# First attention: 12 of a unit's 64 score banks copied in 16 bits by the scalar engine and folded by the vector engine

### Which function is being tuned?

```python
q = _heads(x_q @ Wq.T + bq)
k = _heads(x_k @ Wk.T + bk)
v = _heads(x_v @ Wv.T + bv)
scores = jnp.einsum('bhqw,bhkw->bhqk', q, k) / np.sqrt(W).astype(np.float32)
m = mask[:, None, None, :].astype(scores.dtype)
scores = scores - 10000.0 * (1.0 - m)
p = jax.nn.softmax(scores, axis=-1)
h = jnp.einsum('bhqk,bhkw->bhqw', p, v)
```

### What was edited?

For the units after the first, 12 banks (the last of the four key chunks, for three of the four query tiles) go only through the narrow buffer, in two of three of its turns (in the second unit in each turn, until the 12 are used up). The scalar engine copies such a bank to SBUF as bf16 and frees the buffer. When four are there, the vector engine halves them together, 416 to 208, 104, 52 and 26 columns, by element-wise maxima in place, and reduces the 26 left to one. Three sets of four banks are the stage for them. The fold stands up to six ring events behind its last copy. The other 52 banks are reduced as before.

```diff
+MXBUF = 3
+MXCOPIED = 3
...
+        wstage = arena[:, ks_at + QUADS * WK // 2:ks_at + QUADS * WK // 2 + MXBUF * 4 * WCK // 2].bitcast(BF16).rearrange(
+            "p (b j n) -> p b j n", b=MXBUF, j=4)
...
+        COPIED_BANKS = [16 * qt + 12 + j for qt in range(MXCOPIED) for j in range(4)]
+
+        def lay_ring():
+
+            ring, of_unit, t_event, before, slot_used = [], [], {}, [], {}
+            direct = [[i for i in range(UBANKS) if n == 0 or i not in COPIED_BANKS] for n in range(UNITS)]
+            copies = [[] if n == 0 else list(COPIED_BANKS) for n in range(UNITS)]
...
+            def add_max(n, upto):
+
+                while UBANKS - left(n) < upto:
+                    slot = len(ring) % 2
+                    if of_unit and copies[n] and slot and (n == 1 or len(ring) // 2 % 3 != 2):
+                        add_event("copy", n, copies[n].pop(0), 1, slot)
+                    else:
+                        at = direct[n].pop(0)
+                        if slot == 0 and direct[n] and direct[n][0] == at + 1 and UBANKS - left(n) < upto:
+                            direct[n].pop(0)
+                            add_event("max", n, at, 2, slot)
+                        else:
+                            add_event("max", n, at, 1, slot)
...
+        ring, of_unit, t_event, ring_before = lay_ring()
+        copied = [e for e in range(len(ring)) if ring[e][0] == "copy"]
+        nth_copied = {e: i + 1 for i, e in enumerate(copied)}
+        nth_drained = list(itertools.accumulate(e not in nth_copied for e in range(len(ring))))
+        copies_at, fold_after = {}, {}
...
+        for i in range(3, len(copied), 4):
+            at = min(copied[i] + 6, last_of[ring[copied[i]][1]] - 1)
+            while at in nth_copied:
+                at -= 1
+            assert at not in fold_after and at > copied[i]
+            fold_after[at] = i // 4
...
+                def copy_maxima(e):
+
+                    i = nth_copied[e] - 1
+                    act.wait_ge(ring_full, e + 1)
+                    if i >= 4 * MXBUF:
+                        act.wait_ge(copies_folded, i // 4 - MXBUF + 1)
+                    nc.scalar.copy(wstage[:, i // 4 % MXBUF, i % 4, :], ring[e][4][:, 0, 0:WCK]).then_inc(ring_copied, 1)
+
                 for n in range(UNITS):
                     for t in range(WT):
+                        with_scores, behind = copies_at.get((n, t - 1) if t else (n - 1, WT - 1), ([], []))
+                        for e in with_scores:
+                            copy_maxima(e)
                         for half in range(2):
+                            for e in behind if half else ():
+                                copy_maxima(e)
                             k = 2 * (WT * n + t) + half
                             act.wait_ge(wscores, k + 1)
...
+                    last_use = ring_before[e]
+                    if last_use in nth_copied:
+                        pe.wait_ge(ring_copied, nth_copied[last_use])
+                    elif last_use is not None:
+                        pe.wait_ge(ring_free, nth_drained[last_use])
+                    if kind in ("max", "copy"):
...
+                def fold_copies(b):
+
+                    e = copied[4 * b]
+                    n, at = ring[e][1:3]
+                    dve.wait_ge(ring_copied, 4 * b + 4)
+                    z, left = wstage[:, b % MXBUF, :, :], WCK
+                    while left > 26:
+                        left //= 2
+                        step(nc.vector.tensor_tensor(z[:, :, 0:left], z[:, :, 0:left], z[:, :, left:2 * left], ALU.max))
+                    step(nc.vector.tensor_reduce(wmp[:, n % 2, at:at + 4], z[:, :, 0:left], AX.X, ALU.max))
+                    dve.sem_inc(copies_folded, 1)
+
                 for e in range(len(ring)):
-                    drain(e)
-                dve.wait_ge(ring_free, len(ring))
+                    if e not in nth_copied:
+                        drain(e)
+                    if e in fold_after:
+                        fold_copies(fold_after[e])
```

More of the change, by code:

```diff
@@ L11 @@
+import itertools
 import math
@@ L459, in build @@
         ring_free = sem("ring_free")
+        ring_copied = sem("ring_copied")
+        copies_folded = sem("copies_folded")
         wmaxsel_ready = sem("wmaxsel_ready")
@@ L465, in build @@
         wacc_copied = sem("wacc_copied")
-        ring, of_unit, t_event = [], [], {}
         WIDE, NARROW, FIRST = T4[:, 0:2, :], T4[:, 2:3, :], S4[:, 2:4, :]
[L470 to L497, removed]
-        for n in range(UNITS):
[L499 to L505, removed]
@@ L506, in build, with add_event, left, add_lead @@
-        add_event("accT", UNITS - 1, 0, 1, len(ring) % 2)
+        COPIED_BANKS = [16 * qt + 12 + j for qt in range(MXCOPIED) for j in range(4)]
[3 more added lines that the diff above has]
+            copies = [[] if n == 0 else list(COPIED_BANKS) for n in range(UNITS)]
+            def add_event(kind, n, at, banks, slot):
+                before.append(slot_used.get(slot))
+                slot_used[slot] = len(ring)
+                ring.append((kind, n, at, banks, (WIDE, NARROW, FIRST)[slot]))
+            def left(n):
+                return len(direct[n]) + len(copies[n])
+            def add_max(n, upto):
[10 more added lines that the diff above has]
+                            add_event("max", n, at, 1, slot)
+            def add_lead(n):
+                if n + 1 < UNITS:
+                    add_max(n + 1, SETTLE)
+                t_event[n] = len(ring)
+                add_event("maxT", n, 0, 1, len(ring) % 2)
+                if n + 1 < UNITS:
+                    add_max(n + 1, LEAD)
+            for at in range(0, UBANKS, 2):
+                add_event("max", 0, at, 2, at % 4)
+            add_lead(0)
+            of_unit.append(len(ring))
+            for n in range(UNITS):
+                if n:
+                    if n + 1 < UNITS:
+                        add_max(n + 1, LEAD + 6)
+                    add_event("accT", n - 1, 0, 1, len(ring) % 2)
+                if n + 1 < UNITS:
+                    add_max(n + 1, UBANKS)
+                    assert not copies[n + 1]
+                    add_lead(n + 1)
+                of_unit.append(len(ring))
+            add_event("accT", UNITS - 1, 0, 1, len(ring) % 2)
+            return ring, of_unit, t_event, before
@@ new lines, in fills_of @@
+        def fills_of(n, t):
+            first, count = of_unit[n], of_unit[n + 1] - of_unit[n]
+            steps = WT if n + 2 < UNITS else WT - 3
+            start = first + count * min(t, steps) // steps
+            end = first + count * min(t + 1, steps) // steps
+            return start, (start + end) // 2, end
+        ring, of_unit, t_event, ring_before = lay_ring()
+        copied = [e for e in range(len(ring)) if ring[e][0] == "copy"]
+        nth_copied = {e: i + 1 for i, e in enumerate(copied)}
@@ new lines, in build @@
+        nth_drained = list(itertools.accumulate(e not in nth_copied for e in range(len(ring))))
+        copies_at, fold_after = {}, {}
+        for n in range(UNITS):
+            for t in range(WT):
+                start, middle, end = fills_of(n, t)
+                copies_at[n, t] = ([e for e in range(start, middle) if e in nth_copied],
+                                   [e for e in range(middle, end) if e in nth_copied])
+        last_of = {}
+        for e in range(len(ring)):
+            if ring[e][0] == "max":
+                last_of[ring[e][1]] = e
@@ L909, in fill @@
                     kind, n, at, banks, o = ring[e]
-                    if ring_before[e] is not None:
-                        pe.wait_ge(ring_free, ring_before[e] + 1)
-                    if kind == "max":
+                    last_use = ring_before[e]
[4 more added lines that the diff above has]
+                    if kind in ("max", "copy"):
                         pe.wait_ge(wqz_ready, n // 2 + 1)
@@ L933, in wscore @@
                     if t == 0:
-                        pe.wait_ge(ring_free, t_event[n] + 1)
+                        pe.wait_ge(ring_free, nth_drained[t_event[n]])
                     for half in range(2):
@@ L965, in window0 @@
                 for n in range(UNITS):
-                    first, count = of_unit[n], of_unit[n + 1] - of_unit[n]
-                    steps = WT if n + 2 < UNITS else WT - 3
                     for t in range(WT):
-                        start = first + count * min(t, steps) // steps
-                        end = first + count * min(t + 1, steps) // steps
-                        middle = (start + end) // 2
+                        start, middle, end = fills_of(n, t)
                         for e in range(start, middle):
@@ L1401, in drain @@
                         if at + banks == UBANKS:
-                            dve.wait_ge(ring_free, e + 1)
+                            dve.wait_ge(ring_free, nth_drained[e])
                             step(nc.vector.tensor_reduce(wm16.rearrange("p (t j) -> p t j", j=4),
```

(13 more changed lines are left out.)

### What did one profiled run look like?

How to read it: one execution, slowest core, us unless ns; L and a number is a source line. 1 busy time by engine, 2 the same in 40 slices (tenths; PEclk the granted TensorE clock), 3 DMA queues, 4 the chain that set the end, 5 groups by cost and what they waited for, 6 DMA issues and landing times.

```text
span 2056.4 us, 62891 instructions
## 1 busy us (share of the span) xinstructions
PE 1843.0 (90%) x28767; PEld 1095.6 (53%) x28767; DVE 1791.5 (87%) x1815; ACT 1628.3 (79%) x1683; POOL 34.2 (2%) x51
## 2 busy tenths in 40 slices
PE   2778888858879999999999999999999999999986
PEld 1312222225546666666666666666666666666663
DVE  7988888556789999999989999998999999999955
ACT  2846666746669899898989999898999888999960
POOL 1300000000000000000000000000000000000000
PEclk8889999979989999999999999999999999999997
DMA  5000000021000000000000000000000000000000
GB/s 160 1 1 1 1 1 1 1 50 28 20 23 3 2 3 2 3 2 3 3 2 3 3 2 3 2 3 3 3 3 2 2 3 2 3 2 3 3 2 11
DMA packets 12553, 18.79 MB, mean 9 GB/s; under 512 B 5362, under 2 KB 10004, under 8 KB 12156
## 3 DMA queue, kind: packets, MB, share of 16 engines
q1 hardware_dynamic: 11736, 13.89, 2.3%
q10 hardware_dynamic: 548, 0.83, 0.1%
HBM read 14.19 MB, written 0.52 MB: 7 GB/s over the span
## 4 chain that ended last, share of the span: by engine, by line
PE 61%; DVE 23%; ACT 10%; issue 4%; DMA 1%; ACTq 0%; POOL 0%; POOLq 0%; DVEq 0%
PE S L1179 20%; PE A L1196 9%; PE A L1200 7%; PE A L1198 7%; PE A L917 4%; DVE probs L1400 4%; PE A L953 4%; DVE xhat L1736 4%; DVE arena L1733 4%; ACT arena L802 3%; ACT arena L807 3%; DVE arena L1716 2%; DVE arena L1728 2%; PE S L1103 1%; PE A L1153 1%
## 5 line engine op out<-in xcount | busy, mean ns | idle before, releaser
L1179 PE MATMUL S<-arena 64*128 64x512 f16 x4896 | 600.9, 378 | 2.4 <-DVE arena L1716 1.4
L1733 DVE SCALAR_TENSOR_TENSOR arena<-arena 128x2048 f16<-128x2048 f32 x204 | 467.6, 2292 | 79.0 <-ACT arena L807 79.0
L1196 PEld LDWEIGHTS A<-arena 128*128 128x128 bf16 x4896 | 443.0, 98 | 140.5 <-issue 89.6
L1196 PE MATMUL A<-arena 128*128 128x65 f16 x4896 | 479.5, 193 | 10.0 <-DVE xhat L1736 6.4
L1198 PE MATMUL A<-arena 128*128 128x64 f16 x4896 | 476.7, 192 | 0.0
L802 ACT ACTIVATE arena<-S 128x1024 f32<-128x1024 f32 x408 | 396.2, 1024 | 92.7 <-PE S L1179 92.6
L1198 PEld LDWEIGHTS A<-arena 128*128 128x128 bf16 x4896 | 447.7, 98 | 0.0
L807 ACT ACTIVATE arena<-arena 128x2048 f32<-128x2048 f32 x204 | 390.1, 1912 | 6.5
L1179 PEld LDWEIGHTS S<-arena 64*128 64x128 f16 x4896 | 200.5, 94 | 268.3 <-issue 44.5
L1200 PE MATMUL A<-arena 128*128 128x65 f16 x3264 | 317.1, 194 | 0.0
L1200 PE MATMUL A<-arena,xhat 128*128 128x65 f16 x3264 | 317.0, 194 | 0.0
(11 more groups left out here) (239 smaller groups left out, 2400.8 us busy)
## 6 DMA issues: line engine op xcount, KB each, us to landing
arena<-in_ctx_t SPq DMA_DIRECT2D x1, 3328.0 KB, 14.9
arena<-in_ew SPq DMA_DIRECT2D x16, 193.0 KB, 2.4
arena<-in_w SPq DMA_DIRECT2D x1, 1024.0 KB, 8.5
probs<-in_w ACTq DMA_DIRECT2D x1, 576.0 KB, 4.3
xres<-in_x SPq DMA_DIRECT2D x1, 512.0 KB, 6.0
arena<-in_w SPq DMA_DIRECT2D x1, 512.0 KB, 8.8
arena<-in_wo SPq DMA_DIRECT2D x1, 512.0 KB, 3.5
arena<-in_we SPq DMA_DIRECT2D x1, 512.0 KB, 4.4
```

What stands on the lines that cost most here:

```text
L1179: last = nc.tensor.matmul(S4[:, 2 * half + a, :], k[rows, keys], q[rows, p % 2, n], start=(i == 0), stop=(i == 2))
L1196: nc.tensor.matmul(o, p_hi, v1[:, t, a, D1:VW], start=(t == 0 and q % 3 == 0 and a == 0), stop=False, skip_group_check=True)
L1733: nc.vector.scalar_tensor_tensor(out=plow1[g % 2], in0=w, scalar=EXP_LO, in1=hi, op0=ALU.max, op1=ALU.subtract).then_inc(low_done, 1)
```

### How long did it take before?

| | us |
|---|---|
| Median of 3 runs | 2062.62 (2060.72 to 2063.04) |
| Profiled execution | 2058.7 |
| Its span | 2056.4 |
| TensorE busy in the span | 1843.0 |
| Vector engine busy | 1791.5 |
| Scalar engine busy | 1628.3 |

### What happened to the run time?

The edit cost 1.5% of the run time.

The kernel takes 2091.98 us (2091.06 to 2092.32, 4 runs) against 2061.85 us (2060.72 to 2063.04, 4 runs) before: ratio 1.0151, 95% interval 1.0137 to 1.0164. It is 30 us slower. The time lies in the forecast range, near its upper end; the forecast likeliest time was 2080.

What follows compares the result with a forecast made beforehand. The vector engine was taken as the limit: per unit 7.0 us off, 5.4 back in folds, 5.0 idle, so +3.4; over about 6.3 units +21, taken as +17 for overlap, giving 2080 us, range 2056 to 2098.

Steps and rivals of the forecast that it cites:

- the right sign: Whole kernel: slower by over 0.2%, chance 0.73; within 0.2%, 0.10; faster by over 0.2%, 0.17.
- 7.0 us of single reductions a unit: Vector engine: 12 single-bank reductions per unit, 0.584 us each, go to the scalar engine, taking 7.0 us off.
- the 1.61 us of the forecast: Vector engine: a pair and a single reduction together take 1.61 us, against a wide-buffer round trip of 1.64 us.
- a fold at 1.8 us: Vector engine: three added folds per unit cost 1.3 to 2.5 us each, likely 1.8, so 5.4 us come back.
- the 0.62 us in which the one wide buffer is refilled: Wide buffer: with the single bank copied, the vector engine has nothing to do for 0.62 us.
- 8 such gaps or 5.0 us of idle time a unit: Vector engine: 8 uncovered wide-buffer refills of 0.62 us make 5.0 us idle per unit, against 1.6 saved.
- some of this overlap with gaps that exist already: Vector engine: some new idle time may overlap with existing gaps, so +17 us is taken instead of +21.
- 4 of 12 gaps: Wide-buffer refills: a fold or the unit's other work falls into the 0.62 us wait in about 4 of 12 places.
- a copy ahead of the second exponential: Scalar engine: it has room for copies of about 0.5 us, but one before the second exponential can delay the scores.

### Why the forecast had the right sign and too small a size

The main cause: the change takes work from an engine that waits in a loop with TensorE, so that the work taken off becomes idle time, and puts work into the same loop in blocks, which is paid in full. With the copies in place and the four halvings of each fold left out (the last reduction then sees 26 of a bank's 416 columns) the kernel took 2059.97 us against 2059.91 us before, though the vector engine worked 34.9 us less in the stage (the first attention, 250 us of the trace); with the halvings, which last 1.55 us in each of 21 folds or 33 us in all, it takes 2092 us. In one block they cost 32 us, in five pieces 17 (2076.98 us).

- The forecast took 7.0 us of single reductions a unit off the vector engine, 12 of 0.584 us. That was too much. Without the halvings the engine worked 34.9 us less with 5.0 us of small reductions added, so about 39.9 us came off in the stage's 6.3 units, 6.3 us a unit. One reason is that a reduction's start overlaps the end of the one before it, so its length overstates what it adds: in the kernel before, a pair and a single reduction in a row take 1.52 us together, and not the 1.61 us of the forecast.

```profile
245.00 1.52 DVE L1400 TENSOR_REDUCE probs<-A 128x2 f32<-128x832 f32 x2 [0.20 <-PE A L917]
```

- The forecast put a fold at 1.8 us. That was right: 1.84 us in the timeline. The estimate lay between a 16-bit and a 32-bit price. The 16-bit maxima run at (583 - 378) / 416 = 0.49 ns an element, the reductions from PSUM at (1023 - 584) / 416 = 1.06 ns. The Trainium skill, page "VectorE: DVE Perf Modes", section "The perf-mode tier table (the rule you actually need)", says that a two-operand operation on bf16 in SBUF runs at twice the base rate and a reduction always at the base rate. These two numbers agree with it.
- The forecast said that the 0.62 us in which the one wide buffer is refilled would no longer be covered by a single reduction. That was right. The gap of 0.62 us stands in the timeline after, and the idle time ahead of the pair reductions (those of the wide buffer's two banks) went from 19.1 to 54.2 us. When the single reductions were put back while the scalar engine made as many copies from elsewhere, it was 18.9 us and the kernel took 2061.58 us.
- The forecast counted 8 such gaps or 5.0 us of idle time a unit. The count was near: in 47 places of the stage, 7.5 a unit, nothing stands between two pair reductions. Their size was too small: 34 of the 47 are 0.62 us long within 0.04, but 13 last 0.75 to 2.58 us, as TensorE did scores or value products of its fixed order meanwhile, and the mean is 0.81 us. In all the idle time rose by 37.6 us over 6.3 units, 6.0 us a unit.
- The forecast let some of this overlap with gaps that exist already and took 17 us instead of 21. That step failed. Without the halvings the idle time grew by just as much as the work shrank, 34.9 us; nothing was absorbed.
- The forecast priced a fold by its own 1.8 us and let folds and other work cover 4 of 12 gaps; it missed that a block stops the ring. The longest time that TensorE's matmuls stood ahead of a fill for a reduction grew from 0.6 to 2.2 us (0.7 us without the halvings), and the scores behind it came late. Cutting the folds into five pieces, with the same operations, brought the kernel from 2092 to 2077 us.
- It missed TensorE's clock as well. The stage's granted clock is 0.96 after, 0.99 before, 1.00 without the halvings and 0.99 with the folds in pieces; in the stage it fell to the lower level seven times after, once before, never without the halvings and twice with the folds in pieces. Busy time by stretch and timeline of the kernel after show one such fall, to the lower level (1.2 of 2.4 GHz) for most of 266 to 270 us, after TensorE had been busy for 1.63 of 3.00 us:

```profile
263.00:266.00 3.00, 1.63 (x13) 0.51 (x10) 2.20 (x5) 1.72 (x3) 0.00 (x0) 1.00 0.02 5
266.00:270.00 4.00, 4.00 (x18) 0.71 (x17) 1.37 (x2) 2.26 (x4) 0.00 (x0) 0.57 0.00 0
```

```profile
266.36 1.93 PE L1023 MATMUL A<-arena 128*32 128x512 f32 x8
...
270.07 1.02 DVE L1466 TENSOR_REDUCE probs<-A 128x2 f32<-128x832 f32 x1 [2.58 <-PE A L987]
```

The eight value products took 1.93 us there and 1.06 to 1.07 us in the rest of this stretch of the timeline, and the vector engine waited 2.58 us for the next fill. The Trainium skill, page "TensorE: Matmul & The Clock Gate", section "What's actually happening", describes the lower clock as the default that activity lifts; the fall behind a stretch in which TensorE was busy for 1.63 of 3.00 us agrees. No run separates the share of the clock, but it has a bound. By an estimate for an engine that never waits, a clock of 0.96 over 280 us costs no more than 0.04 x 280 = 11 us, and one of 0.99 no more than 2.5 us before and 2.7 us with the folds in pieces. By that estimate the clock holds at most 11 of the 30 us, and at most as much of the 15 us that the pieces give back.

- The forecast feared that a copy ahead of the second exponential would delay the scores. No such delay was clear of the noise in this ring: as many copies beside the kept reductions cost 1.7 us (interval of the ratio 0.9999 to 1.0018).

With the folds in pieces 17 us are still paid, though the vector engine idles 57.7 us of the stage. About 10 of them lie in 23 places where two pieces stand around a single reduction that covers the refill already: there the pair reductions start 2.23 us apart and not 1.79. A piece alone between two pair reductions costs nothing (1.78 against 1.77 us).

What stays open is the rest of these 17 us. And in a ring of three single buffers, copies and folds in pieces still cost 6.9 us (2054.43 against 2047.51 us). There the loads for the scores waited 21.4 us for exponentials in 140 to 405 us, against 6.0 us without copies in 140 to 390 us; a part of the scalar engine's copies in that is likely, but wasn't tested.

### What carries over to other kernels?

Before work is taken off the busiest engine, look for what its work hides: if two engines hand one buffer to and fro, the loop of refill and drain sets the pace, and work removed beside it comes back as idle time. Work that drains no buffer, put into such a loop, should come in pieces smaller than the wait it is meant to fill, and each piece should stand where nothing else covers that wait. And an engine busy for 35.3 of 40 us isn't proof that less work on it is less time; leaving the new work out in an experiment shows in one run what the removal alone is worth.

### What was not expected of the hardware?

A ring of three single buffers, with nothing copied, is faster than the wide and the narrow one: 2047.51 us, ratio 0.9932 (0.9915 to 0.9948). Timeline of that kernel:

```profile
229.50 3.79 DVE L1463 TENSOR_REDUCE probs<-A 128x1 f32<-128x416 f32 x7
...
233.52 3.08 DVE L1463 TENSOR_REDUCE probs<-A 128x1 f32<-128x416 f32 x6 [0.23 <-PE A L984]
```

Single reductions in a row from PSUM take 3.08 / 6 = 0.51 us a bank, while the mean length of one is 0.581 us, as its start overlaps the one before. A pair with a single reduction right behind it adds 1.52 - 0.58 = 0.94 us, 0.47 us a bank. So reading two banks at once saves only 0.04 us a bank here, and it ties up two of three banks in one hand-over. That the hand-over is why the three single buffers are faster was not tested.
